# A macaron transformer block on one core: the K and Q projections as three float32r products of parts

**Profiler page.** One profiled execution on the slowest core, in us unless ns is written; L12 is line 12 of the kernel. 1 busy time (PEld: TensorE's weight loads), 2 busy tenths in 40 slices (PEclk: granted clock), 3 DMA queues, 4 the chain that ended last, 5 costly groups with the idle time before them and its releaser, 6 DMA issues.

```text
span 720.0 us, 13965 instructions
## 1 busy us (share of the span) xinstructions
PE 687.1 (95%) x4770; PEld 375.8 (52%) x4770; DVE 583.8 (81%) x881; ACT 599.6 (83%) x524; POOL 181.0 (25%) x149
## 2 busy tenths in 40 slices
PE   8987999999999999999999999999999999999876
PEld 7864445444554545444544455454544554544456
DVE  6977787988788778978897878877896789789885
ACT  5775888989988988899888988899889988898543
POOL 2322131311222112213131213112222113133541
PEclk9999999999999999999999999999999999999998
DMA  3000000000000000000000000000000000000002
GB/s 103 13 1 0 1 15 2 1 1 15 0 0 0 4 11 0 0 4 11 0 0 0 15 0 0 0 7 7 0 0 4 0 0 0 0 1 1 0 1 59
DMA packets 9526, 5.01 MB, mean 7 GB/s; under 512 B 672, under 2 KB 9376, under 8 KB 9504
## 3 DMA queue, kind: packets, MB, share of 16 engines
q1 hardware_dynamic: 8832, 4.20, 2.1%
q10 hardware_dynamic: 672, 0.52, 0.2%
HBM read 3.67 MB, written 1.05 MB: 7 GB/s over the span
## 4 chain that ended last, share of the span: by engine, by line
PE 32%; DVE 27%; issue 27%; ACT 8%; POOL 4%; DVEq 1%; ACTq 0%; POOLq 0%
DVE psums L1109 12%; PE psum L497 11%; PE psum L519 7%; ACT probs L748 5%; PE psum L480 3%; PE psum L475 2%; POOL psums L869 2%; DVE K L1025 2%; PE psum L444 2%; ACT clamped L727 2%; PE psum L416 2%; DVE rden L1083 2%; DVE den_t L1075 2%; PE psum L438 2%; DVE den_b L1080 1%
## 5 line engine op out<-in xcount | busy, mean ns | idle before, releaser
L1109 DVE TENSOR_TENSOR psums<-psums,probs 128x1024 f32<-128x1024 f32 (+3 forms) x272 | 300.4, 1104 | 30.7 <-ACT probs L748 21.4
L727 ACT ACTIVATE clamped<-psum 128x2048 f32<-128x2048 f32 (+2 forms) x200 | 262.6, 1337 | 61.5 <-PE psum L497 58.0
L748 ACT ACTIVATE probs<-clamped 128x3072 f32<-128x3072 f32 (+3 forms) x136 | 255.9, 1916 | 11.0 <-ACT clamped L727 8.7
L519 PE MATMUL psum<-probs,V 128*64 128x512 f32 (+3 forms) x1280 | 251.7, 529 | 5.6 <-DVE V L1048 4.1
L497 PE MATMUL psum<-Qs,K 64*128 64x512 f32 (+3 forms) x1920 | 220.2, 372 | 0.0
L497 PEld LDWEIGHTS psum<-Qs,K 64*128 64x128 f32 x1920 | 161.2, 185 | 65.8 <-issue 35.5
L862 POOL TENSOR_TENSOR probs<-probs,causal 128x256 f32<-128x256 f32 (+1 forms) x96 | 104.6, 1113 | 290.7 <-ACT probs L748 290.7
L519 PEld LDWEIGHTS psum<-probs,V 128*64 128x64 f32 x1280 | 89.1, 137 | 159.0 <-issue 147.5
L869 POOL TENSOR_TENSOR psums<-psums,probs 128x1024 f32<-128x1024 f32 x16 | 38.1, 2382 | 166.0 <-DVE psums L1109 166.0
L438 PE MATMUL psum<-xaT,WT 128*64 128x512 f32 x256 | 68.7, 616 | 0.9 <-DVE xaT L1053 0.9
L1107 DVE COPY psums<-probs 128x1024 f32<-128x1024 f32 x32 | 39.2, 1226 | 11.4 <-POOL probs L862 11.1
(11 more groups left out here) (108 smaller groups left out, 432.4 us busy)
## 6 DMA issues: line engine op xcount, KB each, us to landing
X<-in_L_attn_x_dram SPq DMA_DIRECT2D x4, 256.0 KB, 5.6
out_dram<-X SPq DMA_DIRECT2D x4, 256.0 KB, 2.3
raw_qkv<-in_L_attn_Wq_dram SPq DMA_DIRECT2D x8, 64.0 KB, 1.8
raw_qkv<-in_L_attn_Wk_dram SPq DMA_DIRECT2D x8, 64.0 KB, 2.0
raw_qkv<-in_L_attn_Wv_dram SPq DMA_DIRECT2D x8, 64.0 KB, 2.1
raw_o<-in_L_attn_Wo_dram SPq DMA_DIRECT2D x8, 64.0 KB, 1.9
w_up_nat<-in_L_ffn_w_up_dram ACTq DMA_DIRECT2D x1, 256.0 KB, 4.3
w_dn_nat<-in_L_ffn_w_down_dram ACTq DMA_DIRECT2D x1, 256.0 KB, 5.2
```

What stands on the lines that cost most here:

```text
L519: last = pe.matmul(o, V[:, jt, DH * a:DH * (a + 1)], probs[:, u % PBUF, a, col:col + width], start=first, stop=last_one)
L727: act.activation(clamped[:, u % CBUF:u % CBUF + n, :, off:CH], banks[:, :, :, off:CH], ACT.Tanh, scale=SCALE / SOFTCLAMP).then_inc(clamp_d ...
L748: act.activation(probs[:, u % PBUF:u % PBUF + n, :, off:CH], clamped[:, u % CBUF:u % CBUF + n, :, off:CH], ACT.Exp, scale=SOFTCLAMP).then_ ...
L1109: dve.tensor_tensor(total, total, new, ALU.add).then_inc(summed, 1)
```

**Timings so far.**

| | before |
|---|---|
| time, median of 3 runs | 722.25 us (720.22 to 725.54) |
| profiled execution: its time, its span | 721.77 us, 720.0 us |
| granted TensorE clock, mean | 0.994 |
| TensorE busy | 687.1 us, 95% |
| ScalarE busy | 599.6 us, 83% |
| VectorE busy | 583.8 us, 81% |
| GpSimd busy | 181.0 us, 25% |
| K and Q projections, TensorE (L438) | 256 records, 68.7 us |
| scores (L497), probs times V (L519), TensorE | 220.2 us, 251.7 us |

**Reference program.**

```python
def attention(x, Wq, Wk, Wv, Wo):           # x: 1 x 2048 x 128; 16 heads of 64 channels
    q, k, v = (einsum('bnd,fd->bnf', x, W) split into heads for W in (Wq, Wk, Wv))
    sim = einsum('bhid,bhjd->bhij', q, k) * 64 ** -0.5
    sim = 50.0 * tanh(sim / 50.0)
    attn = softmax(where(causal, sim, lowest))
    return einsum('bnf,df->bnd', (attn @ v) merged, Wo)

x = x + 0.5 * ffn(layernorm(x))             # ternary weights, rms norm, gelu, d_ff 512
x = x + attention(layernorm(x), Wq, Wk, Wv, Wo)
x = x + 0.5 * ffn(layernorm(x))
```

**Modification.** The tokens get a HIGH and a LOW part as well, xa_high (a float32r copy, ScalarE) and xa_low (the difference, VectorE), once for all pairs, during pair 0. The weights of K and Q get such parts once a pair, both on VectorE, when the WT job is taken; V's weights stay float32. For pairs 1 to 7 each K or Q job is three full-array float32r products that accumulate in the bank: low weights by high tokens, high by high, high by low tokens. Pair 0 keeps the float32 products. The declarations of the four tiles and three semaphores are left out below, but for the tiles.

```diff
@@ -199,6 +199,10 @@
         raw_o = sb("raw_o", [P, P])
         WT = sb("WT", [P, 3, P])
         WoT = sb("WoT", [P, D])
+        xa_high = sb("xa_high", [P, N], F32R)
+        xa_low = sb("xa_low", [P, N], F32R)
+        WT_high = sb("WT_high", [P, 2, P], F32R)
+        WT_low = sb("WT_low", [P, 2, P], F32R)
@@ -433,10 +440,16 @@
                     pe.wait_ge(side_taken, base + i_in)
                 if kind in "KQV" and first:
                     pe.wait_ge(side_taken, first_count("xa", c))
-                if kind in "KQ":
+                if kind in "KQ" and first:
                     for half in HALVES:
                         last = pe.matmul(bank[half, :], WT[:, "QKV".index(kind), half], xaT[:, cols],
                                          start=True, stop=True)
+                elif kind in "KQ":
+                    pe.wait_ge(xa_low_ready, rank[c] + 1)
+                    for n, (wp, tp) in enumerate(PRODUCTS):
+                        last = pe.matmul(bank, (WT_high, WT_low)[wp][:, "QK".index(kind), :],
+                                         (xa_high, xa_low)[tp][:, cols],
+                                         start=(n == 0), stop=(n == len(PRODUCTS) - 1))
                 elif kind == "V":
                     for t in range(TPC):
                         tokens = xaT[:, CH * c + P * t:CH * c + P * (t + 1)]
@@ -654,6 +667,10 @@
                                          scale=ln_scale[:, i:i + 1])
                 ins.then_inc(xa_ready, 1)
 
+            def split_high(r):
+                act.wait_ge(side_taken, first_count("xa", ORDER[r]))
+                act.copy(xa_high[:, cols_of(ORDER[r])], xaT[:, cols_of(ORDER[r])]).then_inc(xa_high_ready, 1)
+
             def high(i, jobs, base, pair, first=False):
 
                 _, kind, c, _ = jobs[i]
@@ -791,6 +808,8 @@
             group(0, 0, lambda: first_high("K", 2), fresh=True)
             for g in range(ROT):
                 round_of(0, g, FIRST_JOBS, 0, True)
+                if g:
+                    split_high(g - 1)
             with act.Fori(0, PAIRS - 1) as p:
                 for g in range(ROT, ROT + GROUPS):
                     round_of(p, g, JOBS, p * NJ + NFJ)
@@ -1015,6 +1034,12 @@
                 dve.wait_ge(side_done, job_no(FIRST_JOBS, "xa", ORDER[r - 2]) + 1)
                 scale_tokens(XA(r), r, ln_scale).then_inc(xa_ready, 1)
 
+            def split_low(r):
+                cols = cols_of(ORDER[r])
+                dve.wait_ge(xa_high_ready, r + 1)
+                dve.tensor_tensor(xa_low[:, cols], xaT[:, cols], xa_high[:, cols].bitcast(F32),
+                                  ALU.subtract).then_inc(xa_low_ready, 1)
+
             def low(bank, c, T, copied):
 
                 cols = slice(CH * c, CH * (c + 1))
@@ -1047,8 +1072,16 @@
                         dve.wait_ge(pv_done, last_use(pair, first_unit[c] + G))
                     dve.tensor_copy(V[:, TPC * c:TPC * (c + 1), :].rearrange("p t f -> p (t f)"),
                                     bank).then_inc(side_taken, 1)
+                elif kind == "WT" and first:
+                    dve.tensor_copy(WT[:, :, :].rearrange("p i f -> p (i f)"), bank[:, 0:3 * P]).then_inc(side_taken, 1)
                 elif kind == "WT":
-                    dve.tensor_copy(WT[:, :, :].rearrange("p i f -> p (i f)"), bank[:, 0:3 * P]).then_inc(side_taken, 1)
+                    dve.tensor_copy(WT_high[:, :, :].rearrange("p i f -> p (i f)"),
+                                    bank[:, 0:2 * P]).then_inc(WT_high_ready, 1)
+                    dve.tensor_copy(WT[:, 2, :], bank[:, 2 * P:3 * P])
+                    dve.wait_ge(WT_high_ready, pair)
+                    dve.tensor_tensor(WT_low[:, :, :].rearrange("p i f -> p (i f)"), bank[:, 0:2 * P],
+                                      WT_high[:, :, :].rearrange("p i f -> p (i f)").bitcast(F32),
+                                      ALU.subtract).then_inc(side_taken, 1)
                 elif kind == "xa":
                     dve.tensor_copy(xaT[:, cols], bank).then_inc(side_taken, 1)
                 elif kind == "ss":
@@ -1184,8 +1217,11 @@
             normalise_xa(3)
             round_of(0, 1, FIRST_JOBS, 0, 0, 0, "B012", first=True)
             round_of(0, 2, FIRST_JOBS, 0, 0, 0, "A01B2", first=True)
+            split_low(0)
             for g in range(3, ROT):
                 round_of(0, g, FIRST_JOBS, 0, 0, 0, "01A2B", first=True)
+                split_low(g - 2)
+            split_low(3)
             with dve.Fori(0, PAIRS - 1) as p:
                 for g in range(ROT, ROT + GROUPS):
                     round_of(p, g, JOBS, p * NJ + NFJ, p * NC + NFC, p * NH + len(SCALAR_HIGH), VECTOR_ORDER[g % GROUPS])
```

More of the change, by code:

```diff
@@ L240, in bass_macaron_block @@
         xa_ready = sem("xa_ready")
+        xa_high_ready = sem("xa_high_ready")
+        xa_low_ready = sem("xa_low_ready")
+        WT_high_ready = sem("WT_high_ready")
         raw_loaded = sem("raw_loaded")
```

**After the run.** New time over old: 1.0069, so slower.

The changed kernel takes 728.11 us (median of 20 runs, 726.42 to 731.1), the kernel before in the same session 722.14 us (720.22 to 727.5). The ratio is 1.0069, with a 95% interval of 1.0052 to 1.0086: slower, by 5.0 us by the ratio and 6.0 by the medians. Single runs of the kernel before lie in groups, near 720, 722 to 723 and 726 us, and their median was 722.14, 722.84 and 725.62 us in three sessions, so a difference of medians is uncertain by some us. The profiled execution has a span of 725.4 us (before 720.0).

The account below looks back on a forecast made before the run. The prediction took TensorE, 86.1 of 87 us busy, to bound the kernel in the seven pair periods. Its terms, -7.3 + 2.8 + 0.8 = -3.7 us, gave 718.5 us, range 709 to 725.

Parts of the forecast that it names:

- The job's length: K and Q jobs of pairs 1 to 7 on TensorE: 0.13 us saved a job, 7.3 us in 56 jobs.
- The sum: Whole kernel: -7.3 us on TensorE, +2.8 us from VectorE, +0.8 us in pair 0, together -3.7 us, giving 718.5 us.
- The pace of 0.25 us: New K and Q products on TensorE: one every 0.25 us, like the score's float32r steps, so 0.75 us a job.
- the price of entering and leaving the full-array shape: K and Q jobs on TensorE: 0.03 us added a job for leaving the full-array shape.
- its first figure, 0.21 us a product: K and Q products on TensorE: about 0.21 us each from mean record durations, 0.64 us for three, before the slower pace.
- VectorE's added work: Weight split on VectorE: 1.2 us, 0.65 more than the copy; 0.4 us a pair reaches TensorE, 2.8 us in all.
- Pair 0: Four token splits, some 0.7 us each on VectorE and about as much on ScalarE; mostly in idle time, 0.8 us lost.
- TensorE as the bound: Seven pair periods: TensorE, 86.1 of 87 us busy, bounds; time taken from its queue counts, as far as others can follow.
- the rival: TensorE and VectorE: shape changes cost 0.15 us each, job's gain gone, VectorE's additions paid in full, 0.65 x 7 + 2; about 728 us.

**Why the prediction was wrong.**

The forecast was 718.5 us, a little faster; the kernel became slower by 0.69%, 728.11 us against 722.14. The main cause is the added splitting on VectorE, ahead of a result that TensorE waits for in each iteration, together with a job (the products of one K or Q projection) on TensorE that did not get shorter. With all the splitting kept and the old float32 products put back, a later iteration of the loop takes about 77.7 us and the first 78.8 (the change 77.8 and 78.9, before 77.3 and 77.2), and the kernel is slower by 0.83% (0.47 to 1.2). With the three products alone and no splitting (the same rounded parts in all three) it takes 77.4 us in every iteration, and the kernel is level with before (ratio 1.0002, 0.9972 to 1.0033).

**The job's length: the step that failed first.** The sum gave a job of three products 0.78 us and a saving of 0.13 us in each of 56 jobs, 7.3 us. It measured 0.90 us, against 0.91 before. The pace of 0.25 us was about right: the second product starts 0.34 us after the first, the third 0.23 us after that, and the next product of another shape 0.33 us after the third. So a forecast gain of 7.3 us was none. What was mis-sized is the price of entering and leaving the full-array shape, put at 0.03 us and really some 0.2 us (0.90 less three products at 0.23 to 0.24): with one product instead of three a job still takes 0.42 us, where a product in midstream costs 0.23 to 0.24. The trace of before had this price ready. In it eight full-array float32r products of the first feed-forward part run back to back into a float32 column-half product:

```profile
33.97 0.48 PE L392 MATMUL psum<-Qs,w_up_t 128*128 128x512 f32 x1
34.28 0.40 PE L393 MATMUL psum<-Qs,w_up_t 128*128 128x512 f32 x1
34.52 0.39 PE L392 MATMUL psum<-Qs,w_up_t 128*128 128x512 f32 x1
...
35.73 0.40 PE L393 MATMUL psum<-Qs,w_up_t 128*128 128x512 f32 x1
36.05 0.65 PE L438 MATMUL psum<-xaT,WT 128*64 128x512 f32 x2
```

The first start to the second is 0.31 us, midstream 0.24, the last to the other shape 0.32: together 0.87 us for three. The forecast took its pace from the score's products, which follow each other in one shape, and so saw no price of a change; and its first figure, 0.21 us a product, does not follow from the mean durations it was read from (they are 0.18 us apart, so half a record would be 0.18 us). That figure did not enter the sum.

In the changed kernel the loads of weights behave differently at the same two places: in midstream a load starts 0.23 us ahead of its product (414.00 and 414.23 us), at either change of shape it starts with it (413.89 us for the first product, 414.78 and 414.79 for the next shape). The Trainium skill, "TensorEngine Tiling (Array Packing)", section "Key Properties", says that changing the tiling mode, not just the tile, drains TensorE. The 0.32 us against 0.24 at the change of shape agrees with that, but no run here separates a drain from the later load of weights.

**VectorE's added work: the right size for the later iterations, in part by luck.** The forecast had 0.65 us more on VectorE for each pair, of which 0.4 us would reach TensorE. The split of the weights holds VectorE 0.86 us (411.96 to 412.82) where the copy held it 0.47 (406.57 to 407.04), 0.39 us more and not 0.65; but all of that reaches TensorE, as the splitting alone makes a later iteration 0.43 us longer. The two errors cancel. The place is the one that was forecast, the wait of the output projection's product for K's low part. VectorE goes from the weights into five sums of probs (4.65 us), takes K's low part behind them, and the product of the output projection, next in TensorE's queue, waits for it. When that low part was taken one sum sooner, with nothing else altered, the changed kernel ended at 721.81 us (ratio to before 0.9976, 0.9951 to 1.0000) and a later iteration fell from 77.80 to 77.03 us. The same reordering in the kernel before gave 0.42 us of these 0.77; the other 0.35 us is what the change had cost there. With the new order in both, the changed kernel's later iterations are only 0.15 us longer, as with the products alone (0.14). So in the later iterations it was not the load on VectorE but its place in the order.

**Pair 0: the step that was too small.** The four splits of tokens were put at 0.7 us each with 0.8 us lost in all. The differences on VectorE take 5.2 us and not 2.8, the last two of them (2.59 us) from 94.81 us on, shortly ahead of the loop, and VectorE reaches the first split of weights late: 1.95 us after the weights' transposes (98.82 to 100.77) where it was 0.82 (96.58 to 97.40). The first iteration is 1.67 us longer, the later ones 0.50, so 1.2 us are put down to this (0.8 was forecast). The splitting as a whole is shown to cause them, as they stay with the old products (78.84 us) and go without the splitting (77.43); that it is the tokens' splits is read from the timeline, and no run left them out alone. Ahead of the loop nothing is lost: at a granted clock of 1.00 (2.4 GHz) the first transposes of the loop start at 96.62 us with all the splits in place (a kernel with one product a job) and at 96.58 us before. The loss appears behind, at the same product of the output projection, which waits 1.49 us here and waited 0.20 before (timelines of the first iteration, before and changed):

```profile
96.58 0.55 PE L449 MATMUL psum<-ident,raw_qkv 128*128 128x128 f32 x3
...
97.40 0.55 DVE L1051 COPY WT<-psum 128x384 f32<-128x384 f32 x1
...
103.17 1.08 PE L480 MATMUL psum<-OT,WoT 128*64 128x512 f32 x4 [0.20 <-DVE K L1025]
```

```profile
98.82 0.55 PE L462 MATMUL psum<-ident,raw_qkv 128*128 128x128 f32 x3
...
100.77 0.42 DVE L1078 CAST WT_high<-psum 128x256 fp32r<-128x256 f32 x1
...
106.20 0.69 DVE L1050 TENSOR_TENSOR K<-psum,K 128x512 fp32r<-128x512 f32 x1
...
106.94 1.08 PE L493 MATMUL psum<-OT,WoT 128*64 128x512 f32 x4 [1.49 <-DVE K L1050]
```

**TensorE as the bound: the premise that failed.** TensorE showed 86.1 of 87 us busy, and the sum let each microsecond taken out of its queue count in full. With one product a job instead of three, 0.48 us less in each of eight jobs of an iteration, only 0.82 of 3.8 us came back (one run); TensorE then stood waiting up to 1.7 us at a time for K's low parts. With these taken one sum sooner, 2.9 us came back in all (one run). So even had the job become 0.13 us shorter, as forecast, the waits could have taken most of it back: here a saving ahead of the wait was worth little until the thing waited for came sooner as well.

**The sum, and the rival.** Seven iterations at 0.50 us and 1.2 us for pair 0 make 4.7 us slower, where the sum had 3.7 us faster; the medians lie 6.0 us apart, the ratio gives 5.0 us, and where the rest arises is not shown. The rival that the prediction named came near the measured time, about 728 us: changes of shape at 0.15 us each that eat the job's gain, and VectorE's additions paid in full (0.65 us in each of seven pairs and 2 us, which makes 728.8). Its first half is what happened, with changes of shape at about 0.1 us each. Its second half was too dear: 0.4 us a pair and 1.2 us were paid. That its number fits so well is partly luck.

**What to carry to other kernels.**

Price a new sequence of matmuls by distances from start to start in the trace, with the first and the last product at a change of shape counted apart (here 0.31 to 0.34 and 0.32 to 0.33 us against 0.23 to 0.24); mean durations and busy shares hide both. Before work is moved from one engine to another, find the waits that remain between the two queues and see on which side of them the saving and the addition fall: 0.4 us an iteration on an engine that is 83% busy was lost in full, since it stood ahead of a result that was waited for. Where such a wait is found, try first to move that result ahead of a neighbour in its queue; in the kernel before this alone was worth 0.56% (0.24 to 0.88).

**What the runs showed of the hardware that was not expected.**

The same VectorE difference of 512 columns, both operands in SBUF, took 0.68 us with GpSimd idle and 1.93 us while GpSimd summed probs. Timeline of VectorE and of GpSimd in the changed kernel:

```profile
81.43 1.93 DVE L1040 TENSOR_TENSOR xa_low<-xaT,xa_high 128x512 fp32r<-128x512 f32 x1
...
87.68 0.68 DVE L1040 TENSOR_TENSOR xa_low<-xaT,xa_high 128x512 fp32r<-128x512 f32 x1
```

```profile
80.42 2.38 POOL L888 TENSOR_TENSOR psums<-psums,probs 128x1024 f32<-128x1024 f32 x1 [13.45 <-DVE psums L1142]
93.72 3.13 POOL L881 TENSOR_TENSOR probs<-probs,causal 128x256 f32<-128x256 f32 x3 [10.92 <-ACT probs L765]
```

The long one ends at 83.36 us, 0.56 us after GpSimd's sum (82.80), as if it had done its work only then; the two behind 94.81 us, beside GpSimd's masks, took 2.59 us together. The Trainium skill, "SBUF — State Buffer", section "SBUF: two separate sides", says that VectorE with two SBUF inputs and a GpSimd instruction that reads SBUF exclude each other for the whole instruction. The rows agree; no run here took GpSimd's sum away to show it.
